# Second attention: probabilities as fp16 halves, turned by transposing DMAs, with the scores of all four heads a batch ahead

### What is the reference?

```python
def _L1_xattn_ref(text_hidden, vision_tokens, vision_mask, Wq, Wk, Wv, Wo):
    # N_HEADS, N_KV_HEADS, HEAD_DIM = 16, 8, 128
    q = (text_hidden @ Wq).reshape(B, T_text, N_HEADS, HEAD_DIM).transpose(0, 2, 1, 3)
    k = (vision_tokens @ Wk).reshape(B, T_vis, N_KV_HEADS, HEAD_DIM).transpose(0, 2, 1, 3)
    v = (vision_tokens @ Wv).reshape(B, T_vis, N_KV_HEADS, HEAD_DIM).transpose(0, 2, 1, 3)
    k = jnp.repeat(k, GROUPS, axis=1)
    v = jnp.repeat(v, GROUPS, axis=1)
    scores = jnp.einsum('bhtd,bhsd->bhts', q, k) / scale
    scores = jnp.where(mask, scores, -jnp.inf)
    attn = jnp.nan_to_num(jax.nn.softmax(scores, axis=-1), nan=0.0)
    out = jnp.einsum('bhts,bhsd->bhtd', attn, v)
    return out.transpose(0, 2, 1, 3).reshape(B, T_text, N_HEADS * HEAD_DIM) @ Wo
...
x = x + _L0_xattn_ref(_layernorm(x), ctx_1024, ...)
x = x + _L0_ffn_ref(_layernorm(x), ...)
x = x + _L1_xattn_ref(_layernorm(x), ctx_1024, mask_BxS2_bf1, ...)
x = x + _L1_ffn_ref(_layernorm(x), ...)
```

### What does the change do?

In the second attention alone (rms is false there), GpSimd writes the high fp16 half from the probabilities, with queries on partitions, and VectorE the low half (`dve_low`). One DMA per head, issued by SP, transposes both halves into `probsT` (`sp_flip`). TensorE's turns, ScalarE's and VectorE's copies from them, and their PSUM banks go; the projections get four banks for two. The scores of all four heads are made in the body before their values. The pair of heads in `halves` is used again by heads 2 and 3, and GpSimd waits for the DMA that read it. SP interleaves the weight loads of the next groups with the transposing DMAs. The prologue and the last body follow.

```diff
-        probsT = s.sb("probsT", [P, 2, 2, ST, 2, S], F16)
+        if rms:
+            probsT = s.sb("probsT", [P, 2, 2, ST, 2, S], F16)
+        else:
+            halves = s.sb("halves", [P, 2, 2, ST, S], F16)
+            probsT = s.sb("probsT", [P, HG, 2, ST, ST, P], F16)
+            recip_up = s.sb("recip_up", [P, HG, ST])
...
-        proj_ps = [s.ps(f"proj{n}", [P, 512]) for n in range(2)]
-        turn_ps = [s.ps(f"turn{n}", [P, 512]) for n in range(2)]
+        proj_ps = [s.ps(f"proj{n}", [P, 512]) for n in range(2 if rms else 4)]
+        if rms:
+            turn_ps = [s.ps(f"turn{n}", [P, 512]) for n in range(2)]
...
@@ pe_values
-                mm = product(2 * pair + 2, out_ps[pair][:, :],
-                             lambda p, k: v[:, buf(v, i), p, k, pair * P:(pair + 1) * P].rearrange("p a c -> p (a c)"),
-                             lambda p, k: probsT[:, p, pair, k, :, :].rearrange("p h q -> p (h q)"))
+                for h in (2 * pair, 2 * pair + 1):
+                    pe.wait_ge(s_flip[h], 16 * i)
+                mm = exact_product(pe, out_ps[pair][:, :].rearrange("p (h t q) -> p h t q", h=2, t=ST),
+                                   lambda p, k: v[:, buf(v, i), p, k, pair * P:(pair + 1) * P].rearrange("p a c -> p (a c)"),
+                                   lambda p, k: probsT[:, 2 * pair:2 * pair + 2, p, :, k, :], ST)
...
@@ pe_body
-                pe_turn_probs(pe, i, 0)
-                pe_scores(pe, i, 2)
                 A(0)
-                pe_turn_probs(pe, i, 1)
-                pe_scores(pe, i, 3)
                 A(1)
+                if B_:
+                    pe_values(pe, i, 0)
+                score(0)
                 A(2)
-                pe_turn_probs(pe, i, 2)
-                pe_values(pe, i, 0)
-                score(0)
-                pe_turn_probs(pe, i, 3)
                 score(1)
                 A(3)
-                pe_values(pe, i, 1)
-                pe_output(pe, i, 0, parB)
-                pe_output(pe, i, 1, parB)
+                score(2)
+                if B_:
+                    pe_values(pe, i, 1)
+                score(3)
+                if B_:
+                    pe_output(pe, i, 0, parB)
+                    pe_output(pe, i, 1, parB)
...
@@ act_exp
-            act.wait_ge(s_pt, 4 * i + h - 1)
+            if rms:
+                act.wait_ge(s_pt, 4 * i + h - 1)
+            else:
+                act.wait_ge(s_pt_lo, 4 * i + h - 1)
...
@@ dve
+        def dve_low(dve, i, h):
+
+            dve.wait_ge(s_norm, 4 * i + h + 1)
+            for qt in range(ST):
+                ins = nc.vector.scalar_tensor_tensor(out=halves[:, h % 2, LO, qt, :], in0=probs[:, h % 2, qt, :],
+                                                     scalar=recip_up[:, h, qt:qt + 1], in1=halves[:, h % 2, HI, qt, :],
+                                                     op0=ALU.mult, op1=ALU.subtract)
+            ins.then_inc(s_pt_lo, 1)
...
@@ dve_body, the end of the order after the change
+                prepare(7)
+                if B_:
+                    dve_output(dve, i, 0, b, parB)
                 prepare(8)
                 if A:
-                    dve_v(dve, a, 0)
-                    dve_recip(dve, a, 1)
+                    dve_low(dve, a, 2)
+                    dve_recip(dve, a, 3)
                 if extra:
                     extra()
-                dve_output(dve, i, 0, b, parB)
-                dve_output(dve, i, 1, b, parB)
+                if A:
+                    dve_low(dve, a, 3)
+                if B_:
+                    dve_output(dve, i, 1, b, parB)
...
@@ pool_norm
+            if h >= 2:
+                pool.wait_ge(s_flip[h - 2], 16 * i)
+            elif not isinstance(i, int):
+                pool.wait_ge(s_flip[h + 2], 16 * i - 16)
+            settle(pool, s_passed)
+            nc.gpsimd.tensor_scalar(recip_up[:, h, :], recip[:, h, :], mask_now[:, S:S + 1], 1.0,
+                                    ALU.mult, ALU.mult).then_inc(s_up, 1)
+            pool.wait_ge(s_up, 4 * i + h - 3)
             settle(pool, s_passed)
             for qt in range(ST):
-                ins = nc.gpsimd.tensor_scalar(probs[:, h % 2, qt, :], probs[:, h % 2, qt, :], recip[:, h, qt:qt + 1],
-                                              PROB_UP if rms else mask_now[:, S:S + 1], ALU.mult, ALU.mult)
+                ins = nc.gpsimd.tensor_scalar(halves[:, h % 2, HI, qt, :], probs[:, h % 2, qt, :],
+                                              recip_up[:, h, qt:qt + 1], 1.0, ALU.mult, ALU.mult)
...
+        def sp_flip(sp, i, h):
+
+            sp.wait_ge(s_pt_lo, 4 * i + h + 1)
+            sp.wait_ge(s_att, 2 * i - 1 + h // 2)
+            settle(sp, s_passed_sp)
+            sp.dma_start_transpose(probsT[:, h, :, :, :, :].rearrange("p a t k q -> p (a t k) q"),
+                                   halves[:, h % 2, :, :, :].rearrange("p a t s -> p (a t s)")).then_inc(s_flip[h], 16)
...
@@ sync
+            def flips(i):
+                for h in range(HG):
+                    sp_flip(sp, i, h)
+
+            def group_of(hg, more):
+                with sp.Fori(0, LOOK) as b:
+                    flips(hg * B + b + 2)
+                sp_tops(sp, hg + 1)
+                with sp.Fori(LOOK, SPLIT_END) as b:
+                    flips(hg * B + b + 2)
+                if more:
+                    sp.wait_ge(s_wlo, NP * (hg + 2))
+                    load(sp, hg + 2)
+                with sp.Fori(SPLIT_END, B) as b:
+                    flips(hg * B + b + 2)
```

More of the change, by code:

```diff
@@ L372, in attention @@
         s_passed, s_passed_pool, s_passed_dve, s_now = (s.sem(n) for n in ("passed", "passed_pool", "passed_dve", "now"))
+        s_passed_sp = s.sem("passed_sp")
         s_mat, s_row, s_tops, s_prep, s_whi, s_wlo = (s.sem(n) for n in ("mat", "row", "tops", "prep", "whi", "wlo"))
@@ L380, in attention @@
             s.sem(n) for n in ("pt", "pt_hi", "pt_lo", "att", "att_hi", "att_lo", "y", "x"))
+        s_up = s.sem("up")
+        s_flip = [s.sem(f"flip{h}") for h in range(HG)]
         s.zero_semaphores()
@@ L405, in free_proj @@
         def free_proj(pe, a, n):
-            m = n - 2
-            if m < 0:
-                m, a = m + NPROJ, a - 1
             if rms:
+                m = n - 2
+                if m < 0:
+                    m, a = m + NPROJ, a - 1
                 if m < 4:
@@ L414, in free_proj @@
                     pe.wait_ge(s_v_lo, 2 * a + m - 4 + 1)
-            elif m < 3:
-                pe.wait_ge(s_qk_lo, 3 * a + m + 1)
+            elif n < 3:
+                pe.wait_ge(s_qk_lo, 3 * a - 3 + n + 1)
             else:
-                pe.wait_ge(s_v_lo, a + 1)
+                pe.wait_ge(s_v_lo, a)
         def xt(part, k, b, tt=None):
@@ L431, in pe_project @@
             free_proj(pe, a, n)
-            out = proj_ps[n % 2]
+            out = proj_ps[n % 2 if rms else n]
             if rms:
@@ L543, in pe_body @@
             a = i + 1
+            B_ = parB is not None
             def A(n):
@@ L656, in act_qk @@
                 settle(act, s_passed)
-                nc.scalar.activation(qk_part(a, HI, n), proj_ps[n % 2][:, :], ACT.Copy,
+                nc.scalar.activation(qk_part(a, HI, n), proj_ps[n][:, :], ACT.Copy,
                                      scale=Q_DOWN if is_q(n) else KV_DOWN).then_inc(s_qk_hi, 1)
@@ L671, in act_v @@
             settle(act, s_passed)
-            nc.scalar.activation(v_part(a, HI, n), proj_ps[(NPROJ - NV + n) % 2][:, :], ACT.Copy,
+            nc.scalar.activation(v_part(a, HI, n), proj_ps[(NPROJ - NV + n) % len(proj_ps)][:, :], ACT.Copy,
                                  scale=KV_DOWN).then_inc(s_v_hi, 1)
@@ L718, in act_body @@
             else:
-                act_probsT(act, i, 0)
                 if A:
                     act_qk(act, a, 0)
[L722 to L725, removed]
                     act_qk(act, a, 1)
[L727 to L730, removed]
+                if B_:
+                    act_attention(act, i, 0)
                 if A:
                     act_exp(act, a, 0, parA)
-                act_attention(act, i, 1)
+                    act_qk(act, a, 2)
+                    act_exp(act, a, 1, parA)
+                    act_v(act, a, 0)
+                    act_exp(act, a, 2, parA)
+                if B_:
+                    act_attention(act, i, 1)
                 if A:
-                    act_v(act, a, 0)
-                    act_exp(act, a, 1, parA)
+                    act_exp(act, a, 3, parA)
                 if extra:
@@ L787, in dve_qk @@
             dve.wait_ge(s_qk_hi, QKL * a + n + 1)
-            src = turn_ps[n % 2] if rms else proj_ps[n % 2]
+            src = turn_ps[n % 2] if rms else proj_ps[n]
             if rms:
@@ L797, in dve_v @@
             dve.wait_ge(s_v_hi, NV * a + n + 1)
-            nc.vector.scalar_tensor_tensor(out=v_part(a, LO, n), in0=proj_ps[(NPROJ - NV + n) % 2][:, :],
```

(125 more changed lines are left out.)

### What did one profiled run look like?

The page is one execution under the profiler, slowest core; times in us unless marked ns, Lnnn a source line. Parts: engine busy times, 40 slices in busy tenths (PEclk is TensorE's granted clock), DMA queues, the critical chain, the costliest instruction groups (busy, mean ns, idle before and its releaser), DMA issues. The chain is left out here.

```text
span 2494.9 us, 48491 instructions
## 1 busy us (share of the span) xinstructions
PE 2162.2 (87%) x13122; PEld 1313.0 (53%) x13152; DVE 1553.3 (62%) x3442; ACT 1245.7 (50%) x2608; POOL 707.2 (28%) x1171
## 2 busy tenths in 40 slices
PE   1699999999999970588838999999999798799999
PEld 1355555555555540244326777777777463444444
DVE  7576766767666556788866757667655588512212
ACT  1556665665665662477725544545544376312111
POOL 1344444444454424544411222222222100000000
PEclk9799999999999995799968999999999899899999
DMA  4100100010010021100011010100000253000000
GB/s 156 56 0 5 51 0 4 0 51 4 0 51 0 0 102 50 38 0 0 0 47 43 7 43 5 43 2 5 1 0 0 53 135 85 0 18 5 13 17 17
DMA packets 30054, 69.04 MB, mean 28 GB/s; under 512 B 3904, under 2 KB 5952, under 8 KB 28416
## 3 DMA queue, kind: packets, MB, share of 16 engines
q1 hardware_dynamic: 29664, 67.54, 8.5%
q10 hardware_dynamic: 288, 0.26, 0.0%
HBM read 63.58 MB, written 4.21 MB: 27 GB/s over the span
## 5 line engine op out<-in xcount | busy, mean ns | idle before, releaser
L1003 POOL TENSOR_SCALAR l1x_probs<-l1x_probs,l1x_recip,l1x_mask_now 128x256 f32<-128x256 f32 x256 | 140.2, 558 | 485.2 <-DVE l1x_recip L766 485.2
L1003 POOL TENSOR_SCALAR l0x_probs<-l0x_probs,l0x_recip 128x256 f32<-128x256 f32 x256 | 119.2, 482 | 317.6 <-DVE l0x_recip L766 317.6
L72 PE MATMUL l0x_out<-l0x_W,l0x_oT 128*128 (+1 forms) x768 | 182.3, 380 | 25.2 <-DVE l0x_oT L782 24.5
L72 PE MATMUL l1x_proj<-l_xT,l1x_W 128*128 (+1 forms) x1536 | 181.9, 275 | 17.1 <-DVE l1x_W L888 16.8
L72 PE MATMUL l0x_proj<-l0x_W,l_xT 128*128 (+1 forms) x768 | 178.3, 383 | 16.0 <-DVE l0x_W L888 16.0
L609 ACT ACTIVATE l0x_probs<-l0x_score,l0x_bias,l0x_gain_q 128x256 f32<-128x256 f32 x256 | 142.3, 566 | 99.0 <-DVE l0x_bias L750 98.9
L72 PE MATMUL l0x_proj<-l0x_W,all_cT 128*128 (+1 forms) x768 | 186.4, 379 | 0.8 <-ACT l0x_natural L620 0.8
L72 PEld LDWEIGHTS l1x_proj<-l_xT,l1x_W 128*128 (+1 forms) x1536 | 151.5, 99 | 37.7 <-DVE l1x_W L888 17.0
L72 PE MATMUL l1x_out<-l1x_W,l1x_oT 128*128 (+1 forms) x768 | 171.0, 379 | 0.0
L1857 PE MATMUL f1w_sums<-f1w_hot,f1w_spread 128*128 128x344 f16 (+1 forms) x688 | 125.3, 334 | 21.3 <-DVE f1w_hot L1840 20.9
L609 ACT ACTIVATE l1x_probs<-l1x_masked,l1x_bias 128x256 f32<-128x256 f32 x256 | 127.4, 501 | 29.3 <-DVE l1x_bias L758 28.7
(11 more groups left out here) (237 smaller groups left out, 4782.0 us busy)
## 6 DMA issues: line engine op xcount, KB each, us to landing
f1w_idx<-in_gu_idxT SPq DMA_DIRECT2D x32, 344.0 KB, 4.6
l_stage<-in_wq SPq DMA_DIRECT2D x8, 1024.0 KB, 5.1
l_stage<-in_wo SPq DMA_DIRECT2D x8, 1024.0 KB, 9.5
f1w_idx<-in_down_idxT SPq DMA_DIRECT2D x42, 128.0 KB, 2.6
all_x<-in_x SPq DMA_DIRECT2D x4, 1024.0 KB, 14.3
f0w_late<-in_out_wT SPq DMA_DIRECT2D x4, 1024.0 KB, 11.2
out_x<-all_x SPq DMA_DIRECT2D x16, 256.0 KB, 2.0
l_stage<-in_gate_wT SPq DMA_DIRECT2D x3, 1024.0 KB, 7.0
```

What stands on the lines that cost most here:

```text
L72: mm = pe.matmul(out, lhs(a, k), rhs(b, k), start=first and n == 0, stop=last and n == len(passes) - 1)
L1003: ins = nc.gpsimd.tensor_scalar(probs[:, h % 2, qt, :], probs[:, h % 2, qt, :], recip[:, h, qt:qt + 1], PROB_UP if rms else mask_now[:, S: ...
```

### What were the times without the change?

| | |
|---|---|
| time, median of 3 runs | 2496.35 us (2494.51 to 2497.71) |
| time of the profiled execution, and its span | 2496.68 us, 2494.9 us |
| busy over the span | PE 2162.2 us, DVE 1553.3, ACT 1245.7, POOL 707.2 |
| scores of the second attention on TensorE, first to last start | 1322.8 to 1954.9 us |
| mean DMA rate over the span | 28 GB/s |

### What did the forecast say?

The prediction took TensorE to bound the kernel where the change acts. From 2496 us it took 56 for the turns and added 16 for waiting and 4 for a longer start: 2460 us, between 2430 and 2590 us.

### Faster or slower?

Slower: a run takes 4.4% more time than it did.

| | before | after |
|---|---|---|
| time, median | 2496.4 us | 2606.5 us |
| ratio, with its 95% interval | | 1.0439 (1.0419 to 1.0460) |
| span of the profiled execution | 2494.9 us | 2604.9 us |
| scores of the second attention, first to last start | 1322.8 to 1954.9 us | 1322.2 to 2055.1 us |
| last update of x in the stage begins | 1969.5 us | 2078.4 us |

The change makes the kernel slower by 110 us, and all but about 1 us of it lies between the first score of the second attention and its last update of x (1969.5 to 2078.4 us, from nearly the same start). One of the four executions of the changed kernel took 9169.2 us at a granted clock of 1.0; no run shows what held it, the other three took 2604.9 to 2606.7 us, and all comparisons here use executions in this faster state.

The account below looks back on a forecast made before the run.

Parts of the forecast that it names:

- TensorE bounds the stage: Second attention: TensorE is busy 100.00 of 100 us at full clock, VectorE 67, ScalarE 54, GpSimd 25.
- the turns cost it 56 us: TensorE's list in the second attention: 128 turns of 0.44 us, all on the path, are saved.
- The transposing DMA: the estimate: Second attention, four 256 KB DMAs a step: each lands in 4 to 5 us, just enough against about 4.5 us.
- DMAs of 6 us: Second attention: transposing DMAs slower than plain ones make a step 24 us, the kernel about 2630 us; slower had chance 0.39.
- a longer start: Start of the second attention: 4 us are added to the kernel's time.
- 0.5 us of waiting in a step, 16 us in all: Second attention: waiting added, mostly where scores closely follow the key projection and where weights are split.
- scores that follow the key projection closely: TensorE's list in the second attention: one of the main places of the 0.5 us of waiting a step.
- the low half of head 3 ahead of the next splits: VectorE's in-order list: this entry stands ahead of the last output and the next projections' splits; no size of its own.

### Why was the prediction wrong?

The prediction was 2460 us, faster, within 2430 to 2590 us; the kernel took 2606.5 us, ratio 1.0439 (1.0419 to 1.0460).

**The main cause.** The change made the kernel slower because the new order of the lists makes TensorE wait twice in every step: 68.0 us in all for the copy of the second pair's attention (oT), whose values lie ready while ScalarE holds other work ahead of them, and 34.8 us for the split k of the next batch (kT), in part because VectorE has other work ahead of it and in part because TensorE itself takes the scores too soon behind the k projection. Behind the first wait, of 2.2 us, TensorE falls to the lower clock in 20 of 31 steps, and the output product takes 39.9 us more (210.9 us for 171.0 us). With the same transposing DMAs, the same buffers and the same operations, and only the lists of three engines in another order, the kernel took 2481.6 us, 0.9937 (0.9920 to 0.9953) of the time before: the order is worth 125 us.

**TensorE bounds the stage, and the turns cost it 56 us: right for the kernel before, a little high for what their removal gives back.** The prediction took 128 turns of 0.44 us off. A quiet step was 19.99 us before (output products that begin at 1847.63 and 1867.62 us); with the lists reordered it is 18.55 us. That is 1.44 us less, 46 us over 32 steps, of the 1.76 us that four turns are. In the change as it was made TensorE no longer bounds the stage: it is idle for about 15% of it.

**The transposing DMA: the estimate was too high, and it was not the main danger.** The prediction took 4 to 5 us for each, from two kinds of plain DMA of the size (others of 256 KB in the same trace land in 2.0 to 9.1 us, so the size alone does not give the time), and saw the way to a slower kernel in DMAs of 6 us, for which it named 2630 us. The measured time lies near that figure by accident. A transposing DMA landed in 3.1 us and held its queue for 1.2 us. The Trainium skill (DMA: Bandwidth & Descriptors, section Latency and other measured facts) has 261 GB/s for a transposing DMA in one kernel and a fixed cost of about 2 us for a DMA, most of it the receipt from the memory written to, with HBM as the slowest. An estimate from these two figures is 1.0 + 2 = 3 us for these 262,144 bytes, which here go to SBUF; the trace has 3.1 us. With halves for four heads, so that GpSimd no longer waited for a DMA of its own step, the kernel took 2596.2 us, 1.0401 of before: the DMAs' landing is worth some 10 us by that way. With the attention copied first as well it is worth 30.5 us (2575.3 us with halves for two heads, 2544.8 us with halves for four), and with all lists reordered the kernel is faster than before though the landing is as long. So the DMAs' landing costs what the order lets it cost. At the start and the end of the stage TensorE waits for them directly, 12.5 us, where it waited 8.0 us before; the 4 us that the prediction set down for a longer start were about right.

**0.5 us of waiting in a step, 16 us in all: this step failed.** TensorE waited 3.3 us in a step (68.0 + 34.8 us over 31 steps).

- The wait for kT was named (scores that follow the key projection closely, the low half of head 3 ahead of the next splits), but its size was a guess and came out at 34.8 us by itself. Its parts could be read before: 0.60 us of ScalarE and 0.69 us of VectorE with the hand-overs between them, 2.1 us in all where nothing else is in the way, against one group of values of 1.3 us that covers them. With the low half of head 3 taken from VectorE's tail, 20.7 us of this wait were left.
- The wait for oT was not seen. The prediction followed VectorE's list to its end and did not lay ScalarE's list beside it: copy of the second pair's attention, behind the exponential of head 2, behind the low half of head 0, behind the masking of head 2. With this copy alone put ahead of that exponential the wait fell from 68.0 to 8.0 us.
- The clock was left out. Before, TensorE was busy for 499.4 of the 500 us from 1400 to 1900 us, at a granted clock of 1.00. After the change a stretch of 4 us in which it is busy for 1.75 us is followed by one with a granted clock of 0.57. The Trainium skill (TensorE: Matmul & The Clock Gate, Part 1) says that the clock is halved or full by how busy the array has been of late; the trace agrees, and the cost here is read from rows: 5.7 us for 18 matmuls of the output product in place of 4.06 us.

The account: -46 us for the turns (as the quiet steps show it), +68.0 for oT, +34.8 for kT, +12.5 for the DMAs, +3.0 for smaller waits, -8.0 for the waits of the kernel before, +39.9 for the output product at the lower clock. That makes 104 of 110 us. The scores have 2.7 us more of busy time than before, and the projections behind them 1.6; the rest was not taken apart.

**The waits don't add.** With the attention copied first the kernel took 2575.3 us, 31 us less than the change, though the wait for oT fell by 60 us and the output product by 33 us: the wait for kT doubled to 72.3 us, and the projections behind the scores took 19 us more (195.1 us for 176.5), as the lower clock now fell on them. The low half of head 3 put behind the next splits, alone, gave 2595.8 us (1.0388 of before); both together 2534.2 us (1.0138). Only when the second q projection stood between the k projection and the scores, so that 2.6 us of work covered the splitting, and VectorE's and ScalarE's lists followed, did the kernel get under the time before. The three forecasts for partial edits with the attention copied first (2510, 2470 and 2475 us, against 2575.3, 2544.8 and 2534.2 us) were too low, by 59 to 75 us, because each counted the wait that it took away, and not the next one behind it with its own loss of clock.

**What remains of the 56 us.** The reordered kernel is 14.5 us faster than before, where the turns alone would make 56 us. In its quiet steps 46 us show. Against that, TensorE waits 31.0 us in the stage where it waited 8.0 us before (13.6 us for the transposing DMAs, most of it in the first and last steps, 12.6 us in three steps in which weights are prepared, 4.8 us of others), and the output product takes 178.2 us for 171.0. That leaves 16 us, close to what was measured. What the quiet steps lack of the 56 us, 0.32 us in each, stands around the scores of head 2: they begin 1.52 us behind the start of a projection that takes 1.31 us where nothing holds it up, and take 0.76 us for 0.65. What holds them was not taken apart.

### What carries over to other kernels?

When work is moved off an engine that never idles, write the new lists of all engines side by side, and for each operand that the engine takes, follow its producer's list back to the entry that waits for something else: what is ready but queued behind what isn't is paid in full by the engine that bounds the stage. An idle time may cost more than itself: here 68.0 us of stops, 2.2 us in each step, cost 39.9 us more because TensorE's clock fell behind most of them. Taking one wait away shows the next. A transfer's landing time should be compared with the slack that the order leaves it; in the reordered kernel one of 3.1 us was covered almost everywhere, and in the change it was not.

### What did the runs show of the hardware?

- A transposing DMA of 256 KB of fp16, from SBUF to SBUF, took 3.0 us at the least and 3.1 us at the median to land, 7.9 us at most. Plain DMAs of 256 KB in the kernel before took, at the median of each kind, from 2.0 us (stores of the result) to 9.1 us (the load of the mask).
- Small operations on GpSimd got longer where VectorE split weights: the multiplication of 2 elements a partition took 1.28 us at 1834.64, with VectorE splitting weights from 1832.48 to 1835.86, and 0.27 us in quiet stretches; the high half (256 elements) took 476 ns at the least, 482 at the median and 1340 at most. Whether the two share a resource, and which, was not tested.
